# Segment sum of a graph layer in plain 32-bit matmuls, one for each tile of 128 edges

**Trace summary.** The page is one execution under the profiler, slowest core; times in us unless marked ns, Lnnn a source line. Parts: engine busy times, 40 slices in busy tenths (PEclk is TensorE's granted clock), DMA queues, the critical chain, the costliest instruction groups (busy, mean ns, idle before and its releaser), DMA issues.

```text
span 4242.3 us, 171969 instructions
## 1 busy us (share of the span) xinstructions
PE 3776.2 (89%) x56072; PEld 3476.0 (82%) x56072; DVE 3916.2 (92%) x8079; ACT 3532.3 (83%) x7682; POOL 2779.5 (66%) x3344
## 2 busy tenths in 40 slices
PE   0221499999999999999999999999999999999995
PEld 0111399999999999999999999999999999999995
DVE  8788799999999999999999999999999999999998
ACT  7111399999999999999999999999999999999994
POOL 0100277777777777777777777777777777777773
PEclk9855699999999999999999999999999999999997
DMA  1300122222222222222222222222222222222232
GB/s 36 37 0 0 24 38 37 37 37 37 37 37 37 37 37 37 37 37 37 37 37 37 37 37 37 37 37 37 37 37 37 37 37 37 37 37 37 37 37 28
DMA packets 324383, 147.39 MB, mean 35 GB/s; under 512 B 187705, under 2 KB 297474, under 8 KB 324354
## 3 DMA queue, kind: packets, MB, share of 16 engines
q0 software_dynamic: 53248, 55.48, 11.8%
q1 hardware_dynamic: 270786, 91.55, 10.2%
q10 hardware_dynamic: 320, 0.00, 0.0%
HBM read 140.92 MB, written 5.33 MB: 34 GB/s over the span
## 4 chain that ended last, share of the span: by engine, by line
PE 88%; DVE 8%; ACT 2%; SPq 1%; issue 1%; POOL 0%; DMA 0%; POOLq 0%; DVEq 0%; ACTq 0%
PE ps_b L994 13%; PE ps_a L975 13%; PE ps_a L976 13%; PE ps_a L977 13%; PE ps_b L985 7%; PE ps_b L984 7%; PE ps_b L983 7%; PE ps_s L1019 6%; PE ps_s L1020 5%; DVE key L593 3%; DVE key L594 3%; PE ps_x L962 2%; PE ps_x L964 2%; PE ps_a L949 1%; ACT hid_lo L446 1%; ACT place_t L446 1%
## 5 line engine op out<-in xcount | busy, mean ns | idle before, releaser
L399 POOL DMA_INDIRECT rows<-node_d,idx x1664 | 1721.1, 1034 | 399.0 <-issue 298.0
L783 DVE SCALAR_TENSOR_TENSOR hid_lo<-ps_a,hid_hi 128x512 f16<-128x512 f32 x2496 | 1630.9, 684 | 28.5 <-ACT hid_hi L463 21.3
L463 ACT ACTIVATE hid_hi<-ps_a 128x512 f16<-128x512 f32 x2496 | 1391.3, 594 | 21.8 <-PE ps_a L977 1.4
L975 PE MATMUL ps_a<-feat,w_src 128*128 128x256 f16 x4992 | 1361.6, 273 | 1.3 <-DVE hid_lo L783 1.3
L976 PE MATMUL ps_a<-feat,w_dst 128*128 128x256 f16 x4992 | 1361.6, 273 | 0.0
L977 PE MATMUL ps_a<-feat,w_lo 128*128 128x256 f16 x4992 | 1361.6, 273 | 0.0
L406 POOL TENSOR_TENSOR vals<-beta,vals 128x512 f32<-128x512 f32 x832 | 870.2, 1046 | 541.8 <-DVE vals L801 534.7
L985 PE MATMUL ps_b<-w_hi,hid_lo 128*128 128x64 f16 (+1 forms) x9984 | 924.9, 183 | 0.0
L984 PE MATMUL ps_b<-w_lo,hid_hi 128*128 128x64 f16 (+1 forms) x9984 | 921.5, 183 | 0.0
L983 PE MATMUL ps_b<-w_hi,hid_hi 128*128 128x64 f16 (+1 forms) x9984 | 920.8, 183 | 0.0
L983 PEld LDWEIGHTS ps_b<-w_hi,hid_hi 128*128 128x128 f16 x9984 | 854.4, 97 | 10.8
(11 more groups left out here) (167 smaller groups left out, 6411.7 us busy)
## 6 DMA issues: line engine op xcount, KB each, us to landing
place_bc<-place_d SPq DMA_DIRECT2D x832, 64.0 KB
hblk<-hsrc_d SPq DMA_DIRECT2D x832, 32.0 KB
rows<-node_d,idx POOLq DMA_INDIRECT x1664, 3.4
node_d<-node SPq DMA_DIRECT2D x1, 1625.0 KB, 21.4
hsrc_d<-node SPq DMA_DIRECT2D x2, 800.0 KB, 21.0
out_dram<-xc SPq DMA_DIRECT2D x1, 1536.0 KB
splace<-in_src_dram SPq DMA_DIRECT2D x1, 768.0 KB
sdst<-in_dst_dram SPq DMA_DIRECT2D x1, 768.0 KB
```

The lines of the kernel that those rows point to most:

```text
L399: pool.indirect_dma_start(out=rows[:, u, t, :], out_offset=None, in_=node_d, in_offset=bass.IndirectOffsetOnAxis(ap=idx[:, u, t:t + 1], ax ...
L463: act.activation(hid_hi[:, s, c, :, :], ps_a[c][:, :, :], ACT.Relu).then_inc(s_hids, 1)
L783: dve.scalar_tensor_tensor(hid_lo[:, s, c, :, :].rearrange("p a g -> p (a g)"), ps_a_flat[c], 0.0, hid_hi[:, s, c, :, :].rearrange("p a g ...
L975: pe.matmul(o, w1_src[:, 2 * c + k, :], feat[:, f, 0, :], start=True, stop=False)
```

**Starting point.**

- time, median of 3 runs: 4249.82 us (4244.15 to 4250.25)
- the profiled execution's own time: 4244.12 us
- its span: 4242.3 us
- TensorE matmuls busy: 3776.2 us (89%)
- VectorE busy: 3916.2 us (92%)
- ScalarE busy: 3532.3 us (83%)
- GpSimd busy: 2779.5 us (66%)
- chain that ended last: TensorE 88%, VectorE 8%, ScalarE 2%

**Task.**

```python
h = jnp.maximum(_layernorm(x, axis=-1), 0.0)
e = jnp.concatenate([h[src], h[dst]], axis=-1)                 # 200000 x 128
g1 = _lrelu(jnp.einsum('ef,hgf->heg', e, gate_w1))             # 4 x 200000 x 64
alpha = _lrelu(jnp.einsum('heg,hog->heo', g1, gate_w2))
a = node_vec[dst][None, :, None] * jnp.exp(alpha)
seg = lambda t: jax.ops.segment_sum(t, src, num_segments=6250)
inv = 1.0 / jax.vmap(seg)(a) + 1e-16
m1 = _lrelu(jnp.einsum('ef,hgf->heg', e, msg_w1))              # 4 x 200000 x 128
beta = _lrelu(jnp.einsum('heg,hog->heo', m1, msg_w2))          # 4 x 200000 x 64
out = x + jnp.mean(jax.vmap(seg)(a * inv[:, src] * beta), axis=0)
```

**Modification.**

`vals_hi`, `vals_lo` and the two instructions that write them are gone; `leave` becomes plain 32-bit (F32) instead of the rounded 32-bit type (F32R), and one matmul for each tile takes `vals` as it is. The waits on the two removed semaphores become waits on `s_weighed` (TensorE) and `s_seg` (VectorE).

```diff
-        vals_hi = sb("vals_hi", [P, 2, TILES, VCOLS], F32R)
-        vals_lo = sb("vals_lo", [P, 2, TILES, VCOLS], F32R)
-        leave = sb("leave", [P, 2, TILES, P], F32R)
+        leave = sb("leave", [P, 2, TILES, P], F32)
...
-            def high(g, s):
-                act.wait_ge(s_weighed, g + 1)
-                if not (fixed(g) and g < 2):
-                    act.wait_ge(s_seg, g - 1)
-                act.activation(vals_hi[:, s, :, :], vals[:, s, :, :], ACT.Copy).then_inc(s_high, 1)
...
                 if not (fixed(g) and g < 2):
-                    dve.wait_ge(s_vals, g - 1)
+                    dve.wait_ge(s_seg, g - 1)
                 dve.tensor_tensor(vals[:, s, :, VALS:VALS + HEADS], expa[:, s, :, :],
...
-            def low(g, s):
-                dve.wait_ge(s_high, g + 1)
-                if not (fixed(g) and g < 2):
-                    dve.wait_ge(s_seg, g - 1)
-                dve.tensor_tensor(vals_lo[:, s, :, :], vals[:, s, :, :], vals_hi[:, s, :, :].bitcast(F32),
-                                  ALU.subtract).then_inc(s_vals, 1)
...
                 pe.wait_ge(s_leave, g + 1)
-                pe.wait_ge(s_vals, g + 1)
+                pe.wait_ge(s_weighed, g + 1)
...
                 for t in range(TILES):
-                    pe.matmul(ps_s[:, :], leave[:, s, t, :], vals_hi[:, s, t, :], start=(t == 0), stop=False)
-                    last = pe.matmul(ps_s[:, :], leave[:, s, t, :], vals_lo[:, s, t, :],
-                                     start=False, stop=(t == TILES - 1))
+                    last = pe.matmul(ps_s[:, :], leave[:, s, t, :], vals[:, s, t, :],
+                                     start=(t == 0), stop=(t == TILES - 1))
```

More of the change, by code:

```diff
@@ L244, in gnn_preln_kernel @@
         s_weighed = sem("s_weighed")
-        s_high = sem("s_high")
-        s_vals = sem("s_vals")
         s_leave = sem("s_leave")
@@ L489, in step @@
                 s = u % 2
-                if not (fixed(g) and g < 2):
-                    high(g - 2, s)
                 if not (fixed(g) and g + 2 >= GROUPS):
@@ L518, in _ @@
                 step(g, g % SLOTS)
-            high(GROUPS - 2, 0)
             exponentials(GROUPS - 1, 1)
-            high(GROUPS - 1, 1)
         @block.vector
@@ L842, in step @@
                     add_up(g - 3, blk)
-                if not (fixed(g) and g < 2):
-                    low(g - 2, s)
                 if begun:
@@ L870, in _ @@
             add_up(g - 2, blks[0])
-            low(g - 1, 0)
             leaving(g, 1)
             weights(g, 1, g % SLOTS)
-            low(g, 1)
             add_up(g - 1, blks[1])
```

**Outcome.** The kernel now needs 7.3% more time.

| | before | after |
|---|---|---|
| time, median (us) | 4250.03 (4 runs) | 4557.85 (4 runs) |
| ratio of after to before | | 1.0728, 95% interval 1.0709 to 1.0746 |
| span of the profiled execution | 4242.3 | 4555.4 |
| TensorE matmuls busy | 3776.2 (89%) | 4093.9 (90%) |
| VectorE busy | 3916.2 (92%) | 3478.8 (76%) |

The account below looks back on a forecast made before the run. TensorE was taken to bound the loop: plain matmuls at 0.87 us a group plus up to 0.1, against 0.58 before, gave 0.36 us more, 300 us over 832 groups; predicted 4550 us, between 4490 and 4640.

Parts of the forecast that it names:

- TensorE sets the pace: In the loop, TensorE has a matmul in flight all the time; 832 groups at about 4.44 us each.
- what ScalarE and VectorE lose: In the loop, one pass over the messages each, off engines that do not set the end: worth almost nothing.
- half of what its rows ahead of the loop say: Segment sum: early plain matmuls, 0.87 us a tile, seem at the lower clock; in the loop 0.44 a tile, 0.87 a group.
- The way to the slow side: Rival: the early plain-matmul price holds in the loop, 1.75 us a group, about 5220 us; no chance of its own given.
- up to 0.1 us more comes for the first weight load: Segment sum in the loop: up to 0.1 us a group on top of the 0.87 us of the plain matmuls.
- The size of the sum: Segment sum on TensorE: 0.29 to 0.39 us a group over the former 0.58; 0.36 taken, 300 us over 832 groups.
- The way to the other side: Rival: plain matmuls run at the present ones' pace, about 0.13 us each, ending at about 4020 us; faster given 4%.

**Why the prediction was right.**

The main cause of the measured outcome: TensorE sets the period of the loop, and the segment sum in plain 32-bit matmuls holds it 0.97 us a group in place of 0.58. With the two plain matmuls put in alone, and both passes of ScalarE and VectorE kept, the kernel took 4555.58 us, 1.0737 times the kernel before; the whole change gave 1.0728.

- That TensorE sets the pace: it does, before and after. The engine has a matmul in flight in 100.00 of 100 us in both loops, and between 1000 and 4000 us no wait of it for another engine is recorded in either.
- That what ScalarE and VectorE lose, one pass over the messages each, is worth almost nothing: shown. With these passes removed and four rounded matmuls kept, the kernel took 4236.65 us against 4240.78 on the same chip, a ratio of 0.9987 (0.9977 to 0.9996), though VectorE's busy time fell from 93.94 to 82.14 us in 100. A VectorE that is busy 94% looks like a second limit, but a limit has to make TensorE wait.
- That a plain matmul costs in the loop half of what its rows ahead of the loop say, 0.44 us a tile: this held. Cutting the columns from 262 to 131 took 0.44 us off a group, so a column costs 0.84 ns in each of two records, and a tile 262 * 2 * 0.84 = 0.44 us. The forecast read the early stretch as one at the lower clock level, although the profile shows a granted 1.00 there, since 12 transposes took 2.79 us in it and 13 took 3.04 where the granted clock was 0.50. Two things bear this out: the early pace of 1.67 ns a column is twice the 0.84 of the loop, and with one rounded matmul a tile the same 12 transposes at the same place took 1.50 us. TensorE had been idle for 33.9 us ahead of the early plain matmuls, and in the middle of the loop it never is. The Trainium skill, in "TensorE: Matmul & The Clock Gate", section "Part 1: The HAM clock gate (the "warmup" mystery)", has an idle array at 1.2 GHz by default, and a busy one at 2.4 GHz. The two paces agree with it. The way to the slow side, that the early price of 1.75 us a group holds in the loop, is out with the 0.97 us measured.
- Why plain matmuls cost so much was not named in the forecast. The Trainium skill, "FP8 and Floating Point Precision", section "TensorE Precision Notes", says that true 32-bit multiplication makes four passes through the array. The times agree with it: a column takes 1.68 ns in the two records of a plain matmul together, and 0.43 ns in an f16 matmul, of which 256 columns pass in 0.11 us.
- That up to 0.1 us more comes for the first weight load: the size was right, the cause was not shown. Some 0.09 us a group go beyond the columns, but they are there with rounded matmuls too: before, the first held TensorE 0.20 us and the next three 0.12. The sum was not hurt by this, as the 0.58 us that it takes off has the same extra in it. What the change adds is the four records alone, 4 * 0.22 us against 4 * 0.12; the f16 matmul behind them, 0.12 us before and 0.11 after, gives some 0.01 us back.
- The size of the sum: 0.36 us a group was forecast and 4.82 - 4.44 = 0.38 measured, so some 17 us too little over 832 groups. 832 * 0.38 is 316 us. The two profiled executions differ by 313.1 us (spans of 4555.4 and 4242.3), and the medians by 307.8, since the profiled execution of the kernel before took 4244.12 us against a median of 4250.03. Part of what is left lies near the two ends of the loop: there TensorE waited 7.0 us for the hidden layer, `beta`, the remainder and the additions of VectorE before, and 2.6 us after. That 4550 us came so near to the 4557.85 measured has some luck in it: about half of the 17 us is made up by what did not arrive of the 316.
- The way to the other side was that a plain matmul runs at the pace of a rounded one, which would have ended at 4020 us. With one rounded matmul a tile in place of the plain one the kernel took 4033.11 us; the two matmuls held TensorE 0.33 us a group, and the plain ones 0.97.

**What to carry to other kernels.**

Count the time that a product holds TensorE, not its matmuls in the source: one plain 32-bit matmul of 262 columns held the engine 0.44 us, two rounded ones 0.24 us, so splitting an operand into a rounded half and a remainder was the cheaper way here, where the other engines had the room for it. Whether such room is free is read from who waits: two engines at 92 to 94% busy gave 0.1% when they were relieved, since in the middle of the loop TensorE never waited for them. A price taken from a row of a nearly idle part of a kernel should be held against another matmul of the same part whose pace is known at both clock levels, and not only against the granted clock shown.

**What the runs showed of the hardware that was not expected.**

The granted clock of 1.00 in the stretch from 130 to 150 us did not go with a full pace: transposes of 128 columns went as fast there as at a granted 0.50 (12 in 2.79 us, 13 in 3.04 us). With one rounded matmul a tile in the loop, 12 of them took 1.50 us at the same place, also at a granted 1.00. So the 1.00 of such an early stretch says nothing of the pace. The first plain or rounded 32-bit matmul of a segment sum, which follows 64-column f16 ones, costs some 0.08 to 0.09 us beyond its columns, in every variant: 0.20 against 0.12 us with rounded ones, and 0.53 - 4 * 0.11 = 0.09 us with plain ones of 131 columns. It is paid once a group, whatever follows; what makes it was not tried.
